# Normalising x one token block ahead, and two waits of VectorE for GpSimd's scatters, in a streamed graph layer with routed experts

## The diff under test

The loading, statistics, root and normalising of x for block u + 1 now happen during block u: statistics at chunk 2, normalising at chunk 32 (it was at 21 for the block itself, at 32 in the last block). Block 0 does it for itself (chunks 12 and 21) and for block 1 (chunks 26 and 32); the last block does none. In the last block the transposes of xn go from chunk 31 to 23 and the user part from 36 to 30, as in the other blocks. There too, VectorE waits before chunk 29 until GpSimd has issued the third scatter, and before chunk 31 until it has issued the fourth, and TensorE makes the counts after chunk 21 in place of 20. At the start of the expert work, the low part of x for the second unit is made before the low part of the first unit's hidden values, and ScalarE rounds x for it ahead of the first unit's last relu.

```diff
+PASSED = {29: 3, 31: 4}
@@ SyncE
             def body(u, par):
-                if not (type(u) is int and u < 2):
-                    sp.wait_ge(xn1_ready, u - 1)
+                if 1 <= u < NB - 1:
+                    sp.wait_ge(xn1_ready, u)
                 for c in range(FULL):
-                    if c == (4 if first else 0):
-                        for p in PARTED:
-                            sp.dma_start(xin[par][p], x_v[u, p]).then_inc(x_full[par], 16)
+                    if first and c == 4:
+                        load_x(0)
+                    if c == (20 if first else 0) and u < NB - 1:
+                        load_x(u + 1)
...
+            def load_x(u):
+                for p in PARTED:
+                    sp.dma_start(xin[u % 2][p], x_v[u, p]).then_inc(x_full[u % 2], 16)
@@ ScalarE
-                    if c == (17 if u < NB - 1 else 15):
-                        std_1(u)
-                        if not first:
-                            std_2(u - 1)
-                    if c == (27 if u < NB - 1 else 35):
+                    if first and c == 17:
+                        std_1(0)
+                    if c == (27 if first else 17) and u < NB - 1:
+                        std_1(u + 1)
+                    if c == (17 if u < NB - 1 else 15) and not first:
+                        std_2(u - 1)
+                    if c == 27:
                         copy_xn1t(u)
...
-            relu_up(0)
+            relu_up(0, range(0, 3))
             x_high(1)
+            relu_up(0, range(3, FC))
@@ VectorE
+                    if u == NB - 1 and c in PASSED:
+                        dve.wait_ge(passed, PASSED[c])
                     split_low(u, c)
...
-                    if c == (12 if first else 2):
-                        stats_1(u, par)
+                    if first and c == 12:
+                        stats_1(0, 0)
+                    if first and c == 21:
+                        norm_1(0, 0)
+                    if c == (26 if first else 2) and u < NB - 1:
+                        stats_1(u + 1, 1 - par)
                     at = STEADY if u < NB - 1 else FINAL
-                    if c == at["norm_1"]:
-                        norm_1(u, par)
+                    if c == NORM_1 and u < NB - 1:
+                        norm_1(u + 1, 1 - par)
...
+            def round_h(s):
+                dve.wait_ge(relu_done, s * FC + 2)
+                nc.vector.tensor_copy(hh[s][:, 0:2, 0:columns(s)], hr[s][:, 0:2, 0:columns(s)]).then_inc(hh_copied, 1)
...
             add_x1t(v)
+            round_h(0)
+            x_low(1)
             split_h(0)
-            x_low(1)
             stats_2(v)
             x_low(2)
+            round_h(1)
             split_h(1)
@@ TensorE
-                    if c == (23 if u < NB - 1 else 31):
+                    if c == 23:
                         turn_xn1(u)
-                    if c == (30 if u < NB - 1 else 36):
+                    if c == 30:
                         user_part(u, par)
...
-                        if c == (31 if u < NB - 1 else 20):
+                        if c == (31 if u < NB - 1 else 21):
                             count(u - 1)
@@ GpSimd, scatter(v), after each of the four indirect DMAs
+                    if v == NB - 2:
+                        pool.sem_inc(passed, 1)
```

More of the change, by code:

```diff
@@ L264, in program @@
         placed, summed, set_up = sem("placed"), sem("summed"), sem("set_up")
-        h_added, hh_copied, half_ready, more_in = sem("h_added"), sem("hh_copied"), sem("half_ready"), sem("more_in")
+        h_added, hh_copied, half_ready, more_in, passed = sem("h_added"), sem("hh_copied"), sem("half_ready"), sem("more_in"), sem("passed")
         ROUTE_STEPS = 17
@@ L855, in page_table @@
                                                in1=table(PBASE, E, BLOCKS)[:, SOON:, :], op0=ALU.mult, op1=ALU.max).then_inc(pages_ready, 1)
-            STEADY = dict(add_x1t=6, stats_2=15, norm_2=18, norm_1=21, gate=24, softmax=27, choose=28, count_rows=29,
+            NORM_1 = 32
+            STEADY = dict(add_x1t=6, stats_2=15, norm_2=18, gate=24, softmax=27, choose=28, count_rows=29,
                           place=35, address=36, slots=37)
-            FINAL = dict(add_x1t=6, stats_2=13, norm_2=16, norm_1=32, gate=17, softmax=20, choose=20, count_rows=21,
+            FINAL = dict(add_x1t=6, stats_2=13, norm_2=16, gate=17, softmax=20, choose=20, count_rows=21,
                          place=24, address=25, slots=26)
@@ L936, in split_h @@
                     if s < 2:
-                        nc.vector.tensor_copy(hh[i][:, 0:2, 0:n], hr[i][:, 0:2, 0:n]).then_inc(hh_copied, 1)
                         dve.wait_ge(hh_copied, s + 1)
```

## The computation

```python
def ref(x, adj, item_feat, W_item, b_item, W_user, b_user, gate_w, gate_b, w1, b1, w2, b2):
    # x: 10000 x 128, adj: 10000 x 10000; 8 experts, 128 -> 512 -> 128, capacity 1563 tokens
    h = item_feat @ W_item.T + b_item
    b = layernorm(x) @ W_user.T + b_user
    x1 = x + relu(adj @ h + b)
    xn = layernorm(x1)
    probs = softmax(xn @ gate_w + gate_b)
    idx = argmax(probs)                       # one expert per token
    pos = running count of the tokens of that expert   # kept if pos < capacity
    y = (relu(xn @ w1[idx] + b1[idx]) @ w2[idx] + b2[idx]) * probs[idx] * kept
    return x1 + y
```

## Where the time went without the edit

| what | value |
|---|---|
| median time | 1342.94 us |
| the profiled execution: its time, its span | 1341.3 us, 1339.5 us |
| TensorE busy | 1319.6 us, 99% |
| VectorE busy | 1239.0 us, 92% |
| ScalarE busy | 1035.6 us, 77% |
| GpSimd busy | 241.2 us, 18% |
| DMA moved over the span | 345 GB/s |
| the stream of the last block ends at about | 1156 us |
| statistics of x for a block, VectorE (bn_stats, bn_aggr) | 0.87 + 0.38 us |
| TensorE idle before the counts of the last block, for their row sums | 0.85 us |
| TensorE idle before the transposes of xn in the last block | 0.41 us |
| TensorE idle before the products up of the second expert unit | 0.64 us |

### Profiler output for the unedited kernel

How to read it: one execution, slowest core, us unless ns; L and a number is a source line. 1 busy time by engine, 2 the same in 40 slices (tenths; PEclk the granted TensorE clock), 3 DMA queues, 4 the chain that set the end, 5 groups by cost and what they waited for, 6 DMA issues and landing times. The chain is left out here.

```text
span 1339.5 us, 19633 instructions
## 1 busy us (share of the span) xinstructions
PE 1319.6 (99%) x6226; PEld 1087.4 (81%) x6226; DVE 1239.0 (92%) x2265; ACT 1035.6 (77%) x1312; POOL 241.2 (18%) x198
## 2 busy tenths in 40 slices
PE   8999999999999999999999999999999999999997
PEld 7888888888788888887888888888888787788887
DVE  7999999999999999999999999999999999867886
ACT  6777878788787887878878787787877777777775
POOL 0000120202102011020201102012020120266666
PEclk9999999999999999999999999999999999999999
DMA  9999999999999999999999999999999999685561
GB/s 364 368 361 376 403 360 391 374 367 401 371 390 368 373 400 366 401 370 366 392 368 392 364 378 389 365 393 362 387 384 361 400 368 389 189 225 161 165 175 35
DMA packets 175107, 462.45 MB, mean 345 GB/s; under 512 B 27333, under 2 KB 65913, under 8 KB 175004
## 3 DMA queue, kind: packets, MB, share of 16 engines
q1 hardware_dynamic: 161180, 449.32, 90.0%
q0 software_dynamic: 13824, 11.88, 3.0%
HBM read 434.48 MB, written 31.52 MB: 348 GB/s over the span
## 5 line engine op out<-in xcount | busy, mean ns | idle before, releaser
L488 ACT ACTIVATE a_hi<-raw 128x1000 fp32r<-128x1000 f32 x779 | 795.7, 1038 | 205.3 <-PE acc L1047 114.3
L684 DVE TENSOR_TENSOR a_lo<-raw,a_hi 128x1000 fp32r<-128x1000 f32 x779 | 896.4, 1195 | 28.0 <-ACT a_hi L488 22.8
L1045 PE MATMUL acc<-a_hi,h_hi 128*128 128x500 f32 x1560 | 627.3, 402 | 2.9 <-DVE a_lo L684 2.6
L1046 PE MATMUL acc<-a_lo,h_hi 128*128 128x500 f32 x1560 | 610.3, 391 | 0.0
L1047 PE MATMUL acc<-a_hi,h_lo 128*128 128x500 f32 x1560 | 605.6, 388 | 0.0
L1045 PEld LDWEIGHTS acc<-a_hi,h_hi 128*128 128x128 f32 x1560 | 294.2, 189 | 84.2 <-DVE a_lo L684 21.7
L1047 PEld LDWEIGHTS acc<-a_hi,h_lo 128*128 128x128 f32 x1560 | 293.9, 188 | 60.3
L1046 PEld LDWEIGHTS acc<-a_lo,h_hi 128*128 128x128 f32 x1560 | 293.5, 188 | 57.1 <-issue 4.4
L1215 POOL DMA_INDIRECT slots<-pay,slot_i x80 | 134.2, 1678 | 940.4 <-DVE slot_i L810 863.5
L1234 POOL DMA_INDIRECT out<-nat_b x64 | 60.2, 941 | 29.0 <-issue 14.8
L602 ACT ACTIVATE yt<-downs,wgt 128x448 f32<-128x448 f32 (+2 forms) x36 | 19.9, 553 | 44.9 <-PE downs L1165 33.5
(11 more groups left out here) (139 smaller groups left out, 1057.1 us busy)
## 6 DMA issues: line engine op xcount, KB each, us to landing
raw<-adj_main SPq DMA_DIRECT2D x780, 500.0 KB, 7.1
xt<-x_t SPq DMA_DIRECT2D x20, 250.0 KB, 6.9
early<-item_t SPq DMA_DIRECT2D x19, 256.0 KB, 6.0
y_all<-yt SPq DMA_DIRECT2D x21, 224.0 KB, 3.2
xin<-x_in SPq DMA_DIRECT2D x20, 224.0 KB
out<-pay SPq DMA_DIRECT2D x20, 224.0 KB
nat_a<-slots SPq DMA_DIRECT2D x16, 225.8 KB, 3.2
nat_b<-slots SPq DMA_DIRECT2D x16, 225.8 KB, 5.5
```

The lines of the kernel that those rows point to most:

```text
L488: nc.scalar.activation(a_hi[n % SPLIT][:], raw[n % RAW][:], ACT.Copy).then_inc(hi_ready, 1)
L684: nc.vector.tensor_tensor(a_lo[n % SPLIT][:], raw[n % RAW][:], a_hi[n % SPLIT][:].bitcast(f32), ALU.subtract).then_inc(lo_ready, 1)
L1045: nc.tensor.matmul(acc[par], wh, hi, start=(t == 0), stop=False)
L1046: nc.tensor.matmul(acc[par], wh, lo, start=False, stop=False)
```

## Measured

The edit hardly moved the run time (-0.44%).

| | before | after |
|---|---|---|
| median of 5 runs | 1342.94 us | 1337.26 us |
| lowest to highest | 1341.24 to 1343.71 | 1335.96 to 1337.64 |
| ratio, 95% interval | | 0.9956 (0.9945 to 0.9966) |
| span of the profiled execution | 1339.5 us | 1335.4 us |

A forecast was written before the change was run, and what follows sets the result against it. VectorE, TensorE and the loads were all taken to run near their limits through the stream. Steady blocks -4.5, first block +1.5, last block with expert start +1 gave -2 us, 1341.0 us; range 1334.5 to 1346.

The forecast's parts named there:

- Steady blocks: Blocks between first and last: normalising at chunk 32 mostly removes TensorE's late weight load; 18 x 0.25 = 4.5 us off.
- The size per block: Steady stream: of about 1 us of such waits per block, 0.25 counted as real gain, the loads being close behind.
- First blocks: Block 0: a second normalising and its statistics, 2.4 us, where VectorE never pauses; charged 1.5 us.
- Last block: Last block plus the start of the expert work: waits, dropped work, counts and reordered units together about 1 us on.
- The waits put off chunk 29 by 1.5 us, and the second adds 0.5: Last block: VectorE's wait for the third scatter delays chunk 29's split some 1.5 us; the second wait adds 0.5.
- Dropping the normalising frees little: Last block: dropping work at chunks 2 and 32 frees little, VectorE being the limit only from about chunk 12 to 29.
- Only the 0.4 us wait for xn goes: Last block: of what dropping that work could free, only TensorE's 0.4 us wait for xn goes.
- the counts, one chunk later: Last block: making the counts a chunk later saves 0.85 us, which the same VectorE limit takes back.
- The reordered first expert units: Start of the expert work: the new order of the first units saves 0.6 us.

## Afterwards

### Why the prediction was right, and which step was wrong

**Steady blocks: right.** The forecast was that moving the normalising of x from chunk 21, in the crowd of VectorE's small work, to chunk 32 lets TensorE wait less, 0.25 us per block and 4.5 us in all. Measured: blocks 2 to 18 gained 5.1 us, 0.3 each, and TensorE's weight loads waited 8.8 us for VectorE over the steady stream in place of 18.9. This is the main cause of the faster kernel. With each block still normalising its own x, but at chunk 32, and its transposes, copy and user part at 34 to 38, the kernel took 1338.15 us against 1342.49 before; with these three as late and the normalising left at 21 it took 1346.93. Over all the kernels measured the stream follows these waits: 8.0 to 9.7 us of them go with 951.5 to 953.0 us for blocks 2 to 18, then 10.7 with 953.3, 18.9 with 956.8, 29.9 with 963.8, and 36.3 with 968.3. Having x a block ahead adds at most 1.6 us of the 5.1, about the spread between kernels with the same steady blocks. With x ahead but normalised at 21, and its transposes and copy at chunks 12 and 16, the kernel took 1353.9 us. What the change of owner gives is room: the transposes and the copy keep chunks 23 and 27 while the normalising goes to 32. How much that room is worth isn't shown beyond the 1.6 us.

**The size per block came out by luck in part: its reason was half wrong.** About 1 us of waits per block was cut to 0.25 because the loads were taken to be close behind and VectorE's total is unchanged. ScalarE's waits for raw chunks fell from 85.1 to 39.2 us when VectorE was more regular, with the same bytes to load, so they were largely a consequence. What made the gain small is that only 10.1 of the 18.9 us of TensorE's waits went, 0.6 us per block, and that about half of what went came back as time. Why half isn't shown. For the rest of each block TensorE already set the pace. How close the loads are behind it is open: the DMA engines moved 379 GB/s before and 381 after.

**First blocks: right in kind, too small.** The second normalising and its statistics in block 0 were charged with 1.5 us. They cost 1.2 us by the end of block 0 and 1.1 more in block 1, where VectorE arrives late and TensorE waits 0.70 and 0.63 us: 2.3 us, nearly all of the 2.4 us of work that VectorE was given. The charge left 0.9 us of it to be absorbed, in a stretch in which VectorE has no pause.

**Last block: wrong.** The forecast was 1 us lost there, the expert work's start included; it gained 1.0 us, and the expert work 0.3 more. Three terms were off.

- *The waits put off chunk 29 by 1.5 us, and the second adds 0.5.* They cost nothing that can be seen: chunk 29 starts 42.69 us after block 18 ended, 42.66 before the change. The forecast took VectorE to be held until the third scatter was through, 1.5 us. It was not held at all: chunk 29 starts 0.16 us before the recorded start of the third scatter, and chunk 31 0.33 us before that of the fourth.
- *Dropping the normalising frees little.* It freed nothing that can be seen, and without the waits it does harm. The kernel before had four splits in a row after chunk 28 and then the small operations of the normalising, and its third scatter took 5.42 us. Without the normalising there are eight in a row. The changed kernel without the two waits took 1348.3 us, with a third scatter of 13.16 us and 7.5 us of TensorE waiting for the expert pages. (That it is the missing normalising is read from VectorE's rows; no run put it back there without the waits.) The two waits are worth 11 us there, and they need wait for nothing: with both set to a count reached before VectorE came to either, the kernel took 1336.42 us. The prediction asked only what the waits would cost VectorE, and not what the longer row of splits would do to GpSimd.
- *Only the 0.4 us wait for xn goes.* The transposes themselves, 0.59 us of TensorE, also left the stretch after chunk 29, in which TensorE sets the pace, for one in which it waits for VectorE anyway. With them put back the block took 59.4 us in place of 58.9, in one execution.

That the counts, one chunk later, would save nothing since VectorE is the limit up to chunk 29 was right: their 0.85 us of idle time is gone, and chunk 29 starts no earlier. The reordered first expert units were given 0.6 us and brought 0.3 in this pair (183.6 us from the end of the stream to the end of the span, then 183.3); two other kernels with the old order took 184.7 and 185.1 us there, three with the new order 182.6 to 183.3, and the one without the waits 185.3, so its size is not settled.

The sum: forecast -4.5 + 1.5 + 1.0 = -2; measured in the two traces -5.1 + 2.3 - 1.0 - 0.3 = -4.1, and -5.7 between the medians. The last block's step is 2.3 us of the difference, and 1.6 us is that the profiled execution before the change was faster than its median. That the total fell near the forecast is in part that the first-block charge, 0.8 us too small, made up for some of this.

### What to carry to other kernels

Where two engines are both busy nearly all the time, place each small operation where its engine has caught up. If its consumers stand in the way, move them later, or give the producer another block's data; here either did. Before you take small operations out of a long row of VectorE instructions, ask who works in its breaks: GpSimd's indirect DMAs may. If one of them gates the next stage, a wait that is already met, put into the row of wide instructions, was enough here to let it through at no visible cost.

### What the runs showed of the hardware

- A scatter of 125 rows per issue took 1.19 to 2.24 us on GpSimd in most cases, but 5.42 to 5.43 us in the last block of three kernels that still had the normalising behind four splits, 13.16 us beside eight splits and what followed them, and two in mid-stream were as long: 12.63 us in the changed kernel, and 13.74 us in the one with the last block's transposes back at chunk 31. The first ended at 773.25 us, as VectorE's unbroken row did (773.34); the second outlasted a 0.27 us pause of VectorE and ended during the next split. Both cost nothing that can be seen, as their blocks took 56.0 us like the others (GpSimd and VectorE after the change):

```profile
760.62 12.63 POOL L1236 DMA_INDIRECT slots<-pay,slot_i  x1 [0.30 <-issue]
...
760.44 4.50 DVE L693 TENSOR_TENSOR a_lo<-raw,a_hi 128x1000 fp32r<-128x1000 f32 x4
764.86 0.68 DVE L728 TENSOR_TENSOR rt<-rt,xt 128x500 f32<-128x500 f32 x1
765.45 7.89 DVE L693 TENSOR_TENSOR a_lo<-raw,a_hi 128x1000 fp32r<-128x1000 f32 x7
773.61 2.54 DVE L693 TENSOR_TENSOR a_lo<-raw,a_hi 128x1000 fp32r<-128x1000 f32 x2 [0.27 <-ACT a_hi L494]
```

  The Trainium skill, "SBUF — State Buffer", section "SBUF: two separate sides", says that VectorE and GpSimd share a pair of SBUF ports under an exclusive lock, and that a VectorE instruction with two SBUF inputs takes part in it only against a GpSimd operation that reads SBUF. It also says that GpSimd can't write the descriptors of its DMAs while VectorE runs an operation in a two-port mode. The splits have two SBUF inputs, and the trace agrees with the lock in that the long scatters lie beside unbroken rows of them; which port a scatter waits for, if any, it doesn't show. It also shows that most scatters beside such rows took 2.06 us or less, so not every one is held up; what decides it is open.
- Two additional wait instructions that were already met were enough to keep the third scatter at 2.1 us, with the splits still starting 1.11 us apart. How they do that can't be seen in the trace. No kernel has only one of them; the scatter ended 0.03 us after the split behind the second one started.
- A counter that GpSimd raises right after each scatter in its program reached 3 before the recorded start of the third scatter: VectorE passed its wait for it and started the next split at 1135.89 us, the scatter's record starts at 1136.05. The profile's records of GpSimd are rough, so the 0.16 us may not be exact; that no pause of VectorE is seen doesn't hang on them.
- Turning and copying xn late, at chunks 34 and 38, with the normalising left at 21, cost 4.6 us between the medians; TensorE's weight loads waited 29.9 us for VectorE in place of 18.9. Why they did is open.
